# Twelve layers over two batches: context loaded by halves, quantized products run batch by batch, 16-bit rounding of the last hidden layer, and the heads' product copied by VectorE

**Profiler page.** The page is one execution under the profiler, slowest core; times in us unless marked ns, Lnnn a source line. Parts: engine busy times, 40 slices in busy tenths (PEclk is TensorE's granted clock), DMA queues, the critical chain, the costliest instruction groups (busy, mean ns, idle before and its releaser), DMA issues.

```text
span 1271.1 us, 22592 instructions
## 1 busy us (share of the span) xinstructions
PE 1108.4 (87%) x9168; PEld 840.2 (66%) x9168; DVE 675.0 (53%) x1357; ACT 524.7 (41%) x947; POOL 204.3 (16%) x258
## 2 busy tenths in 40 slices
PE   2988889998999736999955889999999999999885
PEld 1565568874656514776644567778888888887763
DVE  5345242237888355888633536464445354555366
ACT  1122221114666404888713234444444344444264
POOL 0700148100020010000010121002001123322030
PEclk8998899998999857999967889999999999999997
DMA  9511146562553640000030111113111111200000
GB/s 396 214 54 60 61 159 216 174 190 87 163 159 101 213 147 2 2 2 2 2 133 1 34 53 32 34 34 116 35 34 51 51 51 51 75 18 9 1 1 9
DMA packets 35650, 102.44 MB, mean 81 GB/s; under 512 B 3808, under 2 KB 12256, under 8 KB 33248
## 3 DMA queue, kind: packets, MB, share of 16 engines
q1 hardware_dynamic: 31360, 88.91, 20.9%
q0 software_dynamic: 2752, 9.44, 2.3%
q10 hardware_dynamic: 1440, 2.70, 0.6%
HBM read 85.83 MB, written 15.20 MB: 79 GB/s over the span
## 4 chain that ended last, share of the span: by engine, by line
PE 80%; DVE 10%; ACT 3%; issue 3%; DMA 2%; POOL 1%; SPq 0%; POOLq 0%; DVEq 0%; ACTq 0%
PE ps L1967 10%; PE ps L1916 9%; PE ps L395 7%; PE ps L1554 5%; PE ps L1312 5%; PE ps L1950 5%; PE ps L1812 4%; PE ps L1821 4%; PE ps L388 4%; PE ps L449 3%; PE ps L1545 3%; PE ps L1394 3%; PE ps L1405 2%; DMA vv<-ctx_in 2%; PE ps L988 2%
## 5 line engine op out<-in xcount | busy, mean ns | idle before, releaser
L1967 PE MATMUL ps<-vv,probT 128*128 128x128 f32 x1024 | 135.3, 275 | 0.2 <-ACT probT L2032 0.2
L1967 PEld LDWEIGHTS ps<-vv,probT 128*128 128x128 f32 x1024 | 124.4, 192 | 0.5 <-ACT probT L2032 0.5
L2032 ACT COPY probT<-ps 128x512 f32<-128x512 f32 (+1 forms) x96 | 45.7, 478 | 122.2 <-PE ps L1950 118.6
L2066 ACT ACTIVATE prob<-ps,st,small 128x1024 f32<-128x1024 f32 x64 | 80.0, 1254 | 31.0 <-DVE st L2111 31.0
L1489 DVE TENSOR_REDUCE st<-ps 128x1 f32<-128x512 f32 x128 | 82.4, 685 | 19.3 <-PE ps L1394 13.0
L1950 PE MATMUL ps<-const,prob 128*128 128x128 f32 x544 | 85.6, 273 | 0.0
L1462 ACT ACTIVATE prob<-ps 128x1024 f32<-128x1024 f32 x64 | 65.5, 1025 | 47.8 <-PE ps L1407 29.2
L1854 DVE TENSOR_REDUCE small<-vv 128x4 f32<-128x512 f32 x32 | 21.9, 685 | 117.2 <-ACT vv L1837 117.2
L395 PE MATMUL ps<-xT,big 128*128 128x256 f32 x352 | 79.7, 380 | 1.6 <-ACT big L1004 0.7
L1950 PEld LDWEIGHTS ps<-const,prob 128*128 128x128 f32 x544 | 64.2, 141 | 16.7 <-issue 16.4
L395 PEld LDWEIGHTS ps<-xT,big 128*128 128x128 f32 x352 | 66.5, 190 | 11.9 <-ACT big L1004 1.1
(11 more groups left out here) (421 smaller groups left out, 2244.7 us busy)
## 6 DMA issues: line engine op xcount, KB each, us to landing
big<-blocks_in SPq DMA_DIRECT2D x22, 768.0 KB, 4.3
big<-ctxT_in SPq DMA_DIRECT2D x32, 512.0 KB, 4.1
key_parts<-w POOLq DMA_DIRECT2D x16, 384.0 KB, 4.1
kt<-key_parts SPq DMA_DIRECT2D x32, 192.0 KB, 3.2
vv<-ctx_in SPq DMA_DIRECT2D x2, 2176.0 KB, 21.4
vv<-early_values SPq DMA_DIRECT2D x4, 1088.0 KB, 12.5
kt<-ctxT_in SPq DMA_DIRECT2D x2, 2048.0 KB, 16.8
kt<-key_parts SPq DMA_DIRECT2D x32, 128.0 KB, 3.1
```

Of the source, the lines that this page charges most:

```text
L1967: last = pe.matmul(k.ps[:, 7, 0:P], k.probT[:, ch * P:ch * P + P], v, start=(ch == 0), stop=(ch == MC))
L2032: copy(k.probT[:, lo:hi], k.ps[:, 5 + t % 2, 0:hi - lo]).then_inc(s(copied), 1)
L2066: act.activation(self.prob(u)[:, lo:hi], k.bank(0, hi, 5)[:, lo:hi], ACT.Exp, bias=self.bias[:, i:i + 1], scale=self.scale[b][:, j:j + 1], ...
```

**Timings so far.**

| what | value |
|---|---|
| time of the profiled execution | 1273.29 us, span 1271.1 us, granted TensorE clock 0.935 |
| TensorE busy | 1108.4 us (87%) |
| VectorE, ScalarE, GpSimd busy | 675.0, 524.7, 204.3 us |
| chain that ended last | TensorE 80%, VectorE 10%, ScalarE 3%, DMA 2% |
| start until TensorE's first scores | 30.54 us |
| a layer norm's four transposes (L201) in the chain | 1.13 us |

**Reference program.**

```python
def _layernorm(x, axis=-1, eps=1e-05):
    m = jnp.mean(x, axis=axis, keepdims=True); v = jnp.var(x, axis=axis, keepdims=True)
    return (x - m) / jnp.sqrt(v + eps)
x = x + _L0_xattn_ref(_layernorm(x), ctx_2048, mask_BxS2_bk0)   # one head over 2048 keys, masked
x = x + _L0_attn_ref(...)                                        # mLSTM and gated MLP
x = x + _L0_ffn_ref(...)                                         # 16 experts
x = x + _L1_xattn_ref(...)                                       # 16 heads over 2048 keys
x = x + _L1_attn_ref(...)
x = x + _L1_ffn_ref(...)     # rms, ternary weights, x rounded to 127 steps a row: product 0
x = x + _L2_xattn_ref(...)   # q and output through _w8a8_linear: products 1 and 2
x = x + _L2_attn_ref(...)    # 16 query heads, 4 key heads, 128 tokens: "heads"
x = x + _L2_ffn_ref(...)
x = x + _L3_xattn_ref(...)
x = x + _L3_attn_ref(...)    # differential attention, 32 maps of 128x128: "heads"
x = x + _L3_ffn_ref(...)     # operands cast to fp8 e4m3, gelu(x@g) * (x@u) @ d
def _dyn_quant(x):
    s = jnp.maximum(jnp.max(jnp.abs(x), axis=-1, keepdims=True) / 127.0, EPS)
    return jnp.clip(jnp.round(x / s), -127.0, 127.0), s
def _w8a8_linear(x, w, b):
    qx, sx = _dyn_quant(x); qw, sw = _quant_weight(w)
    return jnp.einsum('bnc,oc->bno', qx, qw) * (sx * sw[:, 0]) + b
```

**Patch.**

- The first batch's keys are loaded third, then the mask, one weight set, the second keys, the first values, the quantized weights, the second values; each has its own semaphore, waited for where it is used. ScalarE sums the mask in place of a VectorE reduction.
- The quantizing of the weights is cut into seven pieces, each laid behind one of VectorE's copies in the first attention; TensorE's turning of them stands behind `early` piece 1.
- A quantized product runs per batch, in two PSUM banks each way. Scaling with upper clip, and lower clip with the rounding addend, are one instruction each; the addend is taken off in ScalarE's copy; both rescalings are one instruction; bias and residual are apart, and the next norm's statistics follow each batch. `bv` is added per group in the attention ahead of product 2.
- A norm's scaling signals each batch; TensorE turns each batch as it comes.
- In the last layer the rounding of the hidden values is done in bf16 throughout, with another multiple of the exponent.
- In `Heads`, the copy of the product `ot` moves from ScalarE to VectorE.
- Left out of the diff: renamed semaphores, counts that follow from the batch signals, two PSUM banks of `early`, where the scale factors are kept.

```diff
--- before.py
+++ after.py
...
+    def stats(k, dve, o, b):
+        o.step(dve.bn_stats(k.st[:, 6 * b:6 * b + 6], k.x[:, b]))
+
+    @staticmethod
     def vector(k, dve, o, n):
+        for b in range(B):
+            Norm.stats(k, dve, o, b)
+        Norm.scaled(k, dve, o, n)
+
+    @staticmethod
+    def scaled(k, dve, o, n):
         st = k.st[:, 0:16]
-        for b in range(B):
...
         for b in range(B):
-            last = dve.tensor_scalar(k.xn[:, b], k.x[:, b], mv[:, b, 0:1], k.st[:, 20 + b:21 + b], ALU.subtract, ALU.mult)
-        last.then_inc(k.s("norm_xn"), 1)
+            dve.tensor_scalar(k.xn[:, b], k.x[:, b], mv[:, b, 0:1], k.st[:, 20 + b:21 + b], ALU.subtract, ALU.mult).then_inc(k.s("norm_xn"), 1)
 
...
-        pe.wait_ge(k.s("norm_xn"), n + 1)
-        turn(k, pe, k.xn, 7).then_inc(k.s("norm_turned"), 1)
+        for b in range(B):
+            pe.wait_ge(k.s("norm_xn"), 2 * n + b + 1)
+            last = turn_batch(k, pe, k.xn, b, 7, b * D)
+        last.then_inc(k.s("norm_turned"), 1)
...
                     pe.wait_ge(self.s("exp"), u + 1)
+                    pe.wait_ge(k.s(f"context_keys{j}"), 16)
                     for n, (lo, hi) in enumerate(self.blocks):
...
+                if j >= 1:
+                    pe.wait_ge(k.s(f"context_values{j - 1}"), 16)
...
+            act.wait_ge(k.s("mask8_in"), 16)
+            for b in range(B):
+                act.activation((self.prob(1), k.probT[:, 0:M])[b], k.mask8[:, b * M:(b + 1) * M], ACT.Copy,
+                               accum_out=k.st[:, 22 + b:23 + b]).then_inc(k.s("kept"), 1)
...
+                    if j == 0:
+                        dve.wait_ge(k.s("kept"), 2)
                     dve.tensor_scalar(k.st[:, 30 + j % 2:31 + j % 2], k.st[:, 28:29], -self.scale, None,
                                       ALU.mult).then_inc(self.s("max"), 1)
+                    if j == 0:
+                        o.step(dve.tensor_scalar(k.st[:, 24:26], k.st[:, 22:24], 0.5, None, ALU.is_ge))
...
                         dve.wait_ge(self.s("turned"), v * self.turns + t + 1)
                         lo, hi = 512 * t, min(512 * t + 512, self.nk)
                         dve.tensor_copy(k.probT[:, lo:hi], k.ps[:, 5 + t % 2, 0:hi - lo]).then_inc(self.s("probT"), 1)
+                        Quant.weights_vector(k, dve, o, (j - 1) * self.turns + t)
...
     @staticmethod
-    def weights_vector(k, dve, o):
+    def factors(k):
+        return k.big[:, 10816:10816 + 6 * P]
+
+    @staticmethod
+    def weights_vector(k, dve, o, part):
         s = k.s
         raw = k.qz[:, 0:6 * D].rearrange("p (w n) -> p w n", w=6)
         sc, div = k.small[:, 324:330], k.small[:, 330:336]
-        dve.wait_ge(s("quant_in"), 16)
...
+        if part == 0:
+            dve.wait_ge(s("quant_in"), 16)
+            o.step(dve.tensor_reduce(sc[:, 0:2], raw[:, 0:2], AX.X, ALU.add, apply_absolute_value=True))
+        elif part == 1:
...
+        elif part == 2:
...
+        elif part == 3:
...
+        elif part == 4:
...
+        elif part == 5:
...
+        elif part == 6:
...
+            dve.sem_inc(s("quant_w"), 1)
...
         pe.wait_ge(s("quant_w"), 1)
+        pe.wait_ge(s("early_copied"), 2)
...
                     o = (c * 2 + r) * P
-                    pe.transpose(k.ps[:, 1 + w, o:o + P], raw[:, w, r, c * P:(c + 1) * P], k.const("ident"))
-        pe.matmul(k.ps[:, 4, :], k.const("ones"), k.probT[:, 0:512], start=True, stop=True)
-        pe.matmul(k.ps[:, 5, 0:256], k.const("ones"), k.probT[:, 512:768], start=True, stop=True).then_inc(s("quant_t"), 1)
+                    pe.transpose(k.ps[:, 3 + w, o:o + P], raw[:, w, r, c * P:(c + 1) * P], k.const("ident"))
+        pe.wait_ge(s("c_finished"), 2 + B)
+        pe.matmul(k.ps[:, 6, :], k.const("ones"), Quant.factors(k)[:, 0:512], start=True, stop=True)
+        pe.matmul(k.ps[:, 7, 0:256], k.const("ones"), Quant.factors(k)[:, 512:768], start=True, stop=True).then_inc(s("quant_t"), 1)
...
+    TURNED, MADE = (7, 4), (6, 5)
 
     @staticmethod
-    def vector(k, dve, o, n, src):
+    def vector(k, dve, o, n, src, bias, finish):
...
         if n == 0:
             for b in range(B):
-                o.step(dve.tensor_tensor_reduce(out=q[:, b], in0=src[:, b], in1=src[:, b], scale=1.0, scalar=0.0,
-                                                op0=ALU.mult, op1=ALU.add, accum_out=k.st[:, 36 + b:37 + b]))
+                last = dve.tensor_tensor_reduce(out=q[:, b], in0=src[:, b], in1=src[:, b], scale=1.0, scalar=0.0,
...
+            o.step(last)
             dve.sem_inc(s("sum_squares"), 1)
+        o.step(dve.tensor_reduce(top, src, AX.X, ALU.max, apply_absolute_value=True))
+        if n == 0:
             dve.wait_ge(s("sum_roots"), 4)
-            o.step(dve.tensor_tensor(src, src, bc(k.st[:, 38:40], 2, D), ALU.mult))
-        o.step(dve.tensor_reduce(sx, src, AX.X, ALU.max, apply_absolute_value=True))
-        if n == 0:
-            o.step(dve.tensor_scalar(sx, sx, 1.0 / 127.0, None, ALU.mult))
+            rs = k.st[:, 38:40]
+            o.step(dve.scalar_tensor_tensor(sx, top, 1.0 / 127.0, rs, ALU.mult, ALU.mult))
             o.step(dve.tensor_scalar(div, sx, 1e-8, None, ALU.add))
+            o.step(dve.reciprocal(div, div))
+            o.step(dve.tensor_tensor(div, div, rs, ALU.mult))
         else:
-            o.step(dve.tensor_scalar(sx, sx, 1.0 / 127.0, 1e-8, ALU.mult, ALU.max))
-            o.step(dve.tensor_copy(div, sx))
-        o.step(dve.reciprocal(div, div))
-        o.step(dve.tensor_tensor(q, src, bc(div, 2, D), ALU.mult))
-        o.step(dve.tensor_scalar(q, q, MAGIC, -MAGIC, ALU.add, ALU.add))
-        dve.tensor_scalar(q, q, 127.0, -127.0, ALU.min, ALU.max).then_inc(s("quant_x"), 1)
+            o.step(dve.tensor_scalar(sx, top, 1.0 / 127.0, 1e-8, ALU.mult, ALU.max))
+            o.step(dve.reciprocal(div, sx))
+        for b in range(B):
+            o.step(dve.tensor_scalar(q[:, b], src[:, b], div[:, b:b + 1], 127.0, ALU.mult, ALU.min))
+            dve.tensor_scalar(q[:, b], q[:, b], -127.0, MAGIC, ALU.max, ALU.add).then_inc(s("quant_x"), 1)
+        if bias is not None:
+            o.step(dve.tensor_tensor(k.x, k.x, bc(bias, 1, B), ALU.add))
         dve.wait_ge(s("quant_ready"), 1)
-        dve.wait_ge(s("quant_y"), n + 1)
-        y = k.ps[:, 6, :].rearrange("p (b d) -> p b d", b=B)
-        o.step(dve.tensor_tensor(q, y, bc(sx, 2, D), ALU.mult))
-        o.step(dve.tensor_tensor(q, q, bc(k.qwrow[:, n], 1, B), ALU.mult))
+        for b in range(B):
+            dve.wait_ge(s("quant_y"), 2 * n + b + 1)
+            o.step(dve.scalar_tensor_tensor(q[:, b], k.ps[:, Quant.MADE[b], 0:D], sx[:, b:b + 1], k.qwrow[:, n], ALU.mult, ALU.mult))
+            finish(b)
+
+    @staticmethod
+    def add(k, dve, o):
+        def finish(b):
+            o.step(dve.tensor_tensor(k.x[:, b], k.x[:, b], k.att[:, b], ALU.add))
+            Norm.stats(k, dve, o, b)
+        return finish
...
     def tensor(k, pe, n):
         s = k.s
-        pe.wait_ge(s("quant_x"), n + 1)
-        turn(k, pe, k.att, 7).then_inc(s("quant_turned"), 1)
+        for b in range(B):
+            pe.wait_ge(s("quant_x"), 2 * n + b + 1)
+            turn_batch(k, pe, k.att, b, Quant.TURNED[b], 0).then_inc(s("quant_turned"), 1)
         pe.wait_ge(s("quant_ready"), 1)
-        pe.wait_ge(s("quant_xq"), n + 1)
-        for b in range(B):
+        for b in range(B):
+            pe.wait_ge(s("quant_xq"), 2 * n + b + 1)
             for c in range(DC):
-                last = pe.matmul(k.ps[:, 6, b * D:(b + 1) * D], k.xq[:, b, c], k.qw[:, n, c], start=(c == 0), stop=(c == 1))
-        last.then_inc(s("quant_y"), 1)
+                last = pe.matmul(k.ps[:, Quant.MADE[b], 0:D], k.xq[:, b, c], k.qw[:, n, c], start=(c == 0), stop=(c == 1))
+            last.then_inc(s("quant_y"), 1)
 
     @staticmethod
     def scalar(k, act, n):
-        act.wait_ge(k.s("quant_turned"), n + 1)
-        act.copy(flat(k.xq), k.bank(7)).then_inc(k.s("quant_xq"), 1)
+        for b in range(B):
+            act.wait_ge(k.s("quant_turned"), 2 * n + b + 1)
+            act.activation(k.xq[:, b].rearrange("p c t -> p (c t)"), k.ps[:, Quant.TURNED[b], 0:D], ACT.Copy, bias=-MAGIC
+                           ).then_inc(k.s("quant_xq"), 1)
 
...
-                act.wait_ge(*self.at("back", i - 1))
-            act.copy(self.ot[:, i % 2], k.ps[:, 6, 0:256]).then_inc(self.s("ot"), 1)
         exp(0, 0)
         exp(0, 1)
         for i in range(n):
             if i + 1 < n:
                 exp(i + 1, 0)
-            if i >= 1:
-                ot(i - 1)
...
 
     def vector(self, dve, o, out, between=None):
...
+        def ot(i):
...
+            dve.wait_ge(*self.at("product", i + 1))
+            if i >= 2:
+                dve.wait_ge(*self.at("back", i - 1))
+            dve.tensor_copy(self.ot[:, i % 2], k.ps[:, 6, 0:256]).then_inc(self.s("ot"), 1)
         o.step(dve.memset(k.ps[:, 6, 0:256], 0.0))
         dve.sem_inc(self.s("ones"), 1)
```

(153 more changed lines are left out.)

6 lines of the change are left out of this document (1 added, 5 removed).

**Predicted.** The prediction took TensorE to bound the kernel; start 15.5, quantized products 12.5, norms 3, tail 2.8 and heads 0.7 sum to 34.5 us saved, so 1237 us. It predicted 1238 us, 8 in 10 between 1230 and 1248.

**Outcome.** Run time went down by 2.3%.

The changed kernel took 1242.44 us (median of 4 runs, 1241.35 to 1244.04) against 1271.95 us for the kernel before in the same comparison: a ratio of 0.9766, with a 95% interval of 0.9749 to 0.9783. That is 29.5 us less.

A forecast was written before the change was run, and what follows sets the result against it.

The forecast's parts named there:

- main step: Start of the kernel: TensorE's first scores begin 19 us earlier; net 15.5 us after what is paid back.
- First keys at 11.5 us: Kernel start: with x and constants alone ahead, first key loads take an estimated 11.5 us instead of 16.8, 19 us earlier.
- The strongest way to the other side: Not faster, about 1272 us: TensorE waits for later loads, VectorE's added work delays its copies; slower 0.02, within 0.2% 0.02.
- What the start pays back: First attention and behind it: turning quantized weights returns 2.5 to 3 us, VectorE's quantizing pieces about 1 us.
- the price of the pieces: First attention: VectorE's quantizing pieces stretch its copies, costing about 1 us.
- Quantized products: Three quantized products: third takes 6 us, saving 4.5; as much in the first, 3.3 in the second; together 12.5 us.
- Norms: Six turned norms: one batch's transposes overlap the other's scaling, 0.5 us each, 3 us.
- Tail: Last layer: four pairs of 0.70 us passes become 16-bit and take half, saving 2.8 us.
- Heads' copy on VectorE: Heads stages: moving the product's copy off ScalarE gives perhaps 0.7 us at the ends, in the second stage perhaps nothing.

**Why the prediction was right in its main step, and where its terms missed.**

**The main cause.** The kernel became 29.5 us faster (1271.95 to 1242.44 us) above all because TensorE no longer waits for the whole context: its first scores began at 11.02 us instead of 30.54, and 5.3 of these 19.5 us were paid back up to the next layer. With the old order of loads and the wait for all of them put back, everything else changed, the kernel took 1264.13 us and its first scores began at 29.71 us. Three quantized products made shorter by 10.2 us together are the second cause; half of it is shown by a run of its own. The last stretch, where the last layer's passes became 16-bit, is the third, with 2.1 us; this and the gain in the norms are read from the chains alone. The forecast was 1238 us, 4.4 us below the result, in a range of 1230 to 1248. The result lies inside that range although nearly every term of the forecast was too large, so the range was right for its width and not for its terms.

**First keys at 11.5 us.** Right: with only x and the constants loaded ahead of them, they let TensorE begin at 11.02 us, and the loads that it then needed (second keys, values, quantized weights) were never waited for in the chain. It was not by much for the weights, which landed 25.9 us behind their issue at 4.88 us and were first read at 34.89 us. The strongest way to the other side, TensorE waiting for later loads, didn't happen.

**What the start pays back: 3.5 us expected, 5.3 measured.** The 3.5 us were 2.5 for turning the quantized weights behind the first attention and 1 for VectorE's quantizing pieces in it. The turning lengthened the stretch after the attention by 2.6 us, as forecast. The attention itself, for which I had about 1 us, grew by 2.7 us. Of these, 0.9 us are the first sixteen multiplications, which took 9.96 us against 9.09, and which I didn't expect. TensorE's weight loads show where it went (timeline of the changed kernel):

```profile
16.27 0.34 PEld L266 LDWEIGHTS ps<-kt,xT 128*128 128x128 f32 x1 [0.52 <-issue]
16.93 0.19 PEld L266 LDWEIGHTS ps<-kt,xT 128*128 128x128 f32 x1 [0.33 <-issue]
```

Up to 16.3 us they come 0.85 us apart, behind that 0.43 us, and a single multiplication took 1.19 us at first and 0.59 us later. In the kernel before, the same two paces stand beside a granted clock of 0.50 (1.2 GHz) up to 34.4 us and 1.00 (2.4 GHz) after. So the slow pace lasted 5.9 us after the change and 4.2 us before. The profile records a granted clock of 1.00 throughout for the changed kernel, also where it ran at the slow pace, so the record of the clock can't be taken at its word here, and why the slow pace lasted longer stays open. What TensorE had done before is not enough to explain it: with the same work ahead, the kernel that moved GpSimd's splits took 9.25 us for these sixteen.

The other 1.8 us stand behind these first multiplications, and 1.4 of them are neither the copies nor the pieces themselves: with GpSimd's splits moved away the stretch fell from 34.2 to 32.8 us. Where GpSimd had finished before the last pieces for another reason (the old order of loads) it took 33.1 us, and in two more kernels in which the two engines worked side by side 35.2 and 35.5 us. The step that failed is the price of the pieces, about 1 us: in the kernel before, GpSimd was idle while they ran, and the forecast counted nothing for the two engines working at once. The Trainium skill, "SBUF — State Buffer", section "Who interferes with whom", says that VectorE and GpSimd share a pair of ports as an exclusive lock: VectorE's two-port modes hold it for the whole instruction, whoever issues second is blocked, and a VectorE pass with two SBUF inputs contends with a GpSimd pass that reads SBUF. The trace agrees nearly: VectorE's clip of 128x512, 1.34 us long where it had taken 0.43 us, began 0.09 us behind the start of a GpSimd pass of 1.15 us and ended 0.28 us behind that pass's end, and a GpSimd pass that began 0.02 us behind a VectorE pass of 1.75 us took 2.74 us, 1.59 longer than usual. Both ended 0.14 us sooner than a full wait and the usual duration would give.

**Quantized products: 12.5 us expected, 10.2 measured.** This is the largest mis-sized term. (Its parts, 4.5, 4.5 and 3.3 us, give 12.3 and not 12.5.) For the third I had 6 us where it had taken 10.6, from the adding of its bias to the next statistics; it took 7.0 (617.15 to 624.12 us). The first lost 4.2 instead of 4.5, the second 2.4 instead of 3.3, the third 3.6 instead of 4.5. The chain after the change shows why:

```profile
619.27 1.28 PE ps L210 x4
620.55 0.57 PE ps L997 x2
...
621.24 0.49 DVE att L972
621.76 0.44 DVE x L978
622.22 0.44 DVE st L169
622.68 0.49 DVE att L972
623.20 0.44 DVE x L978
623.66 0.44 DVE st L169
```

TensorE's program turns both batches (1.28 us, at a granted clock of about 0.5) before it multiplies the first, so the batches are only half a step apart; and behind the product VectorE's three passes for one batch and three for the other come in a row, 2.9 us on the path. Overlap hid a batch behind another engine here, and not behind the same one. With the overlap taken away the three products together took 5.2 us longer, so half of their gain is overlap and half is fewer, fused and moved passes.

**Norms: 3 us expected, about 1.5 measured.** I took half of the four transposes' 1.13 us for each of six norms. But TensorE still does all four in a row; what is hidden is VectorE's scaling of the second batch (0.42 us stand in the chain where 0.74 stood). From the statistics to the first product behind a norm the chain took 4.00 us before and 3.68 us after at the norm that follows the third product, and 0.1 to 0.3 us less at five others, 1.5 us together. The wrong step was which engine's work the overlap removes.

**Tail: 2.8 us expected, 2.1 measured.** Eight VectorE passes of 0.70 us in the last layer were to halve; they became 0.43 and 0.42 us, so each lost 0.27 us instead of 0.35, eight of them 2.2 us. The Trainium skill, "VectorE: DVE Perf Modes", section "The TRN2 errata — SBUF-src ops pay a fixed extra latency per instruction", puts a 32-bit addition of two tensors at (N+151)/0.96 ns, a fixed term and one element a cycle. By that formula the pass before should take 0.69 us for N = 512, and an estimate from it with two elements a cycle for 16-bit data is 0.42 us; the trace agrees with both (0.69, and 0.42 to 0.43 us). A second limit came up behind it, seen in the chain of the changed kernel at the end:

```profile
1228.28 0.59 ACT big L2465
1228.90 0.63 ACT big L2466
1229.53 0.47 ACT big L2468
```

ScalarE's copy, gelu and copy take 1.7 us a piece and now hold the first three pieces, where VectorE's passes held them before.

**Heads' copy on VectorE: 0.7 us gained expected, 1.1 us lost.** A wrong step, in its sign. The copy of the product was to gain a little at the ends of the two attentions over 128 tokens, as TensorE sets the pace in their middle. In the middle it does: a unit of 8 maps took 3.1 to 3.6 us before and after. But at three of the eight units of the second of these stages VectorE also works on the attention's result (1.8 us of passes at the first), and the copy waited behind that. TensorE's four longest waits at the end of the stage were 0.93, 1.23, 0.72 and 0.72 us before and 1.35, 1.50, 1.11 and 0.96 us after. With the copy back on ScalarE they were those of before again, and the stage took 33.6 us instead of 34.8. The first heads stage, which has no such passes, took 19.2 to 19.3 us in all three kernels.

These errors go the same way: 1.3 us too much gain at the start (first scores 0.5 us earlier than forecast, 1.8 us more paid back), 2.3 in the products, 1.5 in the norms, 0.7 in the tail and 1.8 in the heads. They were partly made up by 1.4 us at one place where the granted clock was higher (0.69 against 0.54), which no term had and which is luck as far as this forecast goes, and by 0.7 us of small differences elsewhere, and so 34.5 us expected became 29.0 in the profiled spans.

**What to carry to other kernels.**

When TensorE waits at the start for a large load, split the load by the first use and put what is used later behind it. Here the scores began 18.7 us earlier by it and the span was 19.0 us shorter; what this rests on is that every later piece still landed before its use. Price the work that you lay beside it with the other engines running, GpSimd above all, and price overlap by the engine that does both halves: it hides nothing behind itself. Judge a change of one or two microseconds by the stretch where it acts, in several traces: the totals of one kernel scattered by up to 14 us here. An engine with free time on average is a bad place for a copy that TensorE waits for, if that time is taken up in bursts at just that point.

**What was not expected of the hardware.**

- VectorE and GpSimd lengthened each other's passes two to three times: 0.43 to 1.34 us for a VectorE clip, 1.15 to 2.74 us for a GpSimd subtraction. With the two kept apart, both were back at their usual times. Which pass is hit changes from kernel to kernel, so the duration of one pass is no measure of the harm; the length of the stretch is.
- The first sixteen 128x512 multiplications of the first attention took 9.96, 9.70, 9.45, 9.25, 9.25 and 9.09 us in six kernels, and the next sixteen 7.13 us in all of them. In five of the six, all but the kernel before, the profile records a granted clock of 1.00 from the first one on, although the slowest of them took 1.19 us against 0.59 for most.
- The same sixteen multiplications behind the norm that follows the third product took 5.3 to 6.7 us in six kernels, in step with their mean granted clock: 6.74 and 6.70 us at 0.54, 5.91 at 0.62, 5.30 to 5.37 at 0.69 to 0.70.
